# Second attention: where the projections, transposes and outputs of other batches stand in the order of a head, and when the second score row is made

### What does this kernel compute?

```python
def _L1_attn_ref(x, Wk, Wv, Wq, Wp, bp):
    scale = c ** (-0.5)
    k = x @ Wk
    v = x @ Wv
    q = jnp.einsum('btc,qcd->bqtd', x, Wq)
    wei = jnp.einsum('bqtd,bsd->bqts', q, k) * scale
    wei = jnp.where(causal, wei, -jnp.inf)
    wei = jax.nn.softmax(wei, axis=-1)
    out = jnp.einsum('bqts,bsd->btqd', wei, v)
    out = out.reshape(b, t, -1)
    return out @ Wp + bp
...
x = _layernorm(x + _L1_attn_ref(x, ...), axis=-1)
```

### What does the change do?

Each head has now at most two places for extra work. The first lies behind the transposed scores 1 and is followed by the second half of the weighing of head n-1; the second lies behind the transposed maxima and is followed by the first half of the weighing of head n. Extra work that stood in first and second place is dealt out anew over the heads: the outputs of batch b-1 go from heads 1 and 2 to heads 2 and 3, the transposes and projections of batch b+1 lie in heads 4 to 7. In heads without extra work in the first place, row 6 comes ahead of the weighing and of the transposed scores 2; rows 5 to 1 each come one group of transposed scores earlier than before. ScalarE's and VectorE's programs follow the same order, and on VectorE the normalising of the attention's output, the output's statistics and the extra work stand elsewhere in the head. No arithmetic is added or left out.

```diff
@@ -1318,22 +1318,26 @@
     def rows_of(n):
         return [("row", n, i) for i in reversed(range(NT))]
 
+    def first_extra(b, h):
+
+        if b and h in (2, 3):
+            return ("out", b - 1, 2 * h - 4)
+        if b + 1 < batches:
+            return {5: ("turned", b + 1, 1), 6: ("queries", b + 1, 1), 7: ("values", b + 1)}.get(h)
+
+    def second_extra(b, h):
+
+        if b == 0 and h == 0:
+            return ("queries", 0, 1)
+        if b and h in (2, 3):
+            return ("out", b - 1, 2 * h - 3)
+        if b + 1 < batches:
+            return {4: ("turned", b + 1, 0), 5: ("queries", b + 1, 0), 6: ("keys", b + 1)}.get(h)
+
     def slots_of(b, h):
-        rows = rows_of(HEADS * b + h + 1) if HEADS * b + h + 1 < TOTAL else [None] * NT
-        first, second = [], []
-        if h == 0:
-            first = [("queries", b, 1)]
-        if b and h in (1, 2):
-            first, second = [("out", b - 1, 2 * h - 2)], [("out", b - 1, 2 * h - 1)]
-        if b + 1 < batches:
-            if h == 5:
-                first, second = [("turned", b + 1, 0)], [("turned", b + 1, 1)]
-            if h == 6:
-                first, second = [("queries", b + 1, 0)], [("keys", b + 1)]
-            if h == 7:
-                first = [("values", b + 1)]
-        most = [("max", HEADS * b + h + 1)] if rows[0] else []
-        return [s for s in (*rows[:2], *first, *rows[2:4], *second, *rows[4:], *most) if s]
+        n = HEADS * b + h + 1
+        rows, most = (rows_of(n), ("max", n)) if n < TOTAL else ([None] * NT, None)
+        return [s for s in (rows[0], first_extra(b, h), *rows[1:], most, second_extra(b, h)) if s]
 
     order = [("turned", 0, 0), ("turned", 0, 1), ("queries", 0, 0), ("keys", 0), ("values", 0), *rows_of(0), ("max", 0)]
     for b in range(batches):
@@ -1707,43 +1711,46 @@
             for i in reversed(range(NT)):
                 row(0, i)
             transpose_max(0)
+            def extra(key):
...
+
             for n in range(TOTAL):
                 b, h = divmod(n, HEADS)
                 scores_T(n, 0)
                 row(n + 1, 7)
                 scores_T(n, 1)
-                if n:
+                if first_extra(b, h):
+                    extra(first_extra(b, h))
                     weigh(n - 1, 4, 7)
-                scores_T(n, 2)
-                row(n + 1, 6)
-                if h == 0:
-                    queries(b, 1)
-                if b and h in (1, 2):
-                    project_out(b - 1, 2 * h - 2)
-                if h == 5 and b + 1 < batches:
-                    turned(b + 1, 0)
-                if h == 6 and b + 1 < batches:
-                    queries(b + 1, 0)
-                if h == 7 and b + 1 < batches:
-                    values(b + 1)
+                    scores_T(n, 2)
+                    row(n + 1, 6)
+                else:
+                    row(n + 1, 6)
+                    if n:
+                        weigh(n - 1, 4, 7)
+                    scores_T(n, 2)
+                row(n + 1, 5)
                 scores_T(n, 3)
-                row(n + 1, 5)
+                row(n + 1, 4)
                 scores_T(n, 4)
-                row(n + 1, 4)
-                if b and h in (1, 2):
-                    project_out(b - 1, 2 * h - 1)
-                if h == 5 and b + 1 < batches:
-                    turned(b + 1, 1)
-                if h == 6 and b + 1 < batches:
-                    keys(b + 1)
+                row(n + 1, 3)
                 scores_T(n, 5)
-                row(n + 1, 3)
                 row(n + 1, 2)
+                row(n + 1, 1)
                 scores_T(n, 6)
-                row(n + 1, 1)
                 row(n + 1, 0)
                 scores_T(n, 7)
                 transpose_max(n + 1)
+                extra(second_extra(b, h))
                 weigh(n, 0, 1)
                 scores_T(n, 8)
                 weigh(n, 2, 3)
@@ -1820,26 +1835,20 @@
                 more = b + 1 < batches
                 for m in range(NB):
                     exponential(n, m)
-                    if more and h == 4 and m < NT:
+                    if more and h == 4 and m < 7:
                         normalise_x2(b + 1, m)
+                        if m == 6:
+                            normalise_x2(b + 1, 7)
                     if b and h == 7 and m < NT:
                         normalise_x3(b - 1, m)
-                    if m == 2:
-                        if h == 0:
-                            queries_high(b, 1)
-                        if more and h == 5:
-                            turned_high(b + 1, 0)
-                        if more and h == 6:
-                            queries_high(b + 1, 0)
+                    if m == 1:
+                        extra(first_extra(b, h))
                     if m == 3 and n:
                         copy_out(n - 1)
-                    if m == 4:
-                        if more and h == 5:
-                            turned_high(b + 1, 1)
-                        if more and h == 6:
-                            keys_high(b + 1)
-                    if m == 6:
+                    if m == 5:
                         check(n)
+                    if m == 7:
+                        extra(second_extra(b, h))
             copy_out(TOTAL - 1)
             for t in range(NT):
                 normalise_x3(batches - 1, t)
@@ -2027,55 +2036,50 @@
             for i in reversed(range(NT)):
                 row_max(0, i)
             max_rows(0)
+            def extra(key):
...
+
             for n in range(TOTAL):
                 b, h = divmod(n, HEADS)
                 more = b + 1 < batches
                 row_max(n + 1, 7)
-                if b and h == 1:
-                    for piece in range(len(OUT_PAIRS)):
-                        normalise(b - 1, 1, piece)
-                row_max(n + 1, 6)
-                if h == 0:
-                    queries_low(b, 1)
-                if b and h in (1, 2):
-                    output(b - 1, 2 * h - 2)
-                if more and h == 5:
-                    turned_low(b + 1, 0)
-                if more and h == 6:
-                    queries_low(b + 1, 0)
-                if more and h == 7:
-                    values_in(b + 1)
-                row_max(n + 1, 5)
-                row_max(n + 1, 4)
-                if b and h in (1, 2):
-                    output(b - 1, 2 * h - 1)
-                if more and h == 5:
-                    turned_low(b + 1, 1)
-                if more and h == 6:
-                    keys_low(b + 1)
-                for i in (3, 2, 1, 0):
+                extra(first_extra(b, h))
+                for i in reversed(range(7)):
                     row_max(n + 1, i)
                 max_rows(n + 1)
                 if b and h == 0:
                     invert(b - 1, 1)
-                if h == 4:
-                    invert(b, 0)
-                if h == 5:
+                if b and h == 1:
                     for piece in range(len(OUT_PAIRS)):
-                        normalise(b, 0, piece)
+                        normalise(b - 1, 1, piece)
                 if more and h < 4:
                     residual(b + 1, 2 * h)
                     residual(b + 1, 2 * h + 1)
-                if more and h == 3:
-                    statistics_x2(b + 1)
+                if h == 4:
+                    invert(b, 0)
+                if b and h == 4:
+                    output_stats(b - 1, 0, NT // 2)
                 if b + 2 < batches and h == 4:
                     plan(b + 2)
-                if b and h == 3:
-                    output_stats(b - 1, 0, NT // 2)
-                if b and h == 4:
+                if b and h == 5:
                     output_stats(b - 1, NT // 2, NT)
                 if b and h == 6:
                     statistics_x3(b - 1)
+                if h == 7:
+                    for piece in range(len(OUT_PAIRS)):
+                        normalise(b, 0, piece)
+                extra(second_extra(b, h))
+                if more and h == 3:
+                    statistics_x2(b + 1)
                 compare(n)
             b = batches - 1
             invert(b, 1)
```

More of the change, by code:

```diff
@@ L1709, in _ @@
             transpose_max(0)
+            def extra(key):
+                if key and key[0] == "out":
+                    project_out(*key[1:])
+                if key and key[0] == "turned":
+                    turned(*key[1:])
+                if key and key[0] == "queries":
+                    queries(*key[1:])
+                if key and key[0] == "keys":
+                    keys(*key[1:])
+                if key and key[0] == "values":
+                    values(*key[1:])
             for n in range(TOTAL):
@@ L1810, in check @@
                 nc.scalar.activation(check_round[:, n % 2], checked[:, n % 2], ACT.Copy).then_inc(check_hi, 1)
+            def extra(key):
+                if key and key[0] == "turned":
+                    turned_high(*key[1:])
+                if key and key[0] == "queries":
```

(14 more changed lines are left out.)

### Where does the old version spend its time?

The page is one execution under the profiler, slowest core; times in us unless marked ns, Lnnn a source line. Parts: engine busy times, 40 slices in busy tenths (PEclk is TensorE's granted clock), DMA queues, the critical chain, the costliest instruction groups (busy, mean ns, idle before and its releaser), DMA issues. The chain is left out here.

```text
span 2207.4 us, 32001 instructions
## 1 busy us (share of the span) xinstructions
PE 1867.1 (85%) x10886; PEld 1506.1 (68%) x10887; DVE 1188.3 (54%) x2753; ACT 665.9 (30%) x1166; POOL 373.0 (17%) x312
## 2 busy tenths in 40 slices
PE   5888727888998993798989989927999999999996
PEld 4778617888988993555555555526778878878885
DVE  2566625666666756474666755623445445455353
ACT  2323212222222231253444443515222132122121
POOL 0032242222221103313040010001011011011010
PEclk9989858999999996799989999968999999999998
DMA  4112133221222212333243223225100000000000
GB/s 153 58 57 91 46 112 121 79 74 44 75 78 74 76 43 89 92 83 100 61 117 84 67 46 82 71 78 171 45 10 10 10 20 10 10 19 10 10 10 11
DMA packets 80398, 137.82 MB, mean 62 GB/s; under 512 B 10928, under 2 KB 60464, under 8 KB 78640
## 3 DMA queue, kind: packets, MB, share of 16 engines
q1 hardware_dynamic: 60768, 87.95, 13.8%
q0 software_dynamic: 9472, 38.97, 5.3%
q10 hardware_dynamic: 10064, 9.70, 1.2%
HBM read 84.68 MB, written 34.73 MB: 54 GB/s over the span
## 5 line engine op out<-in xcount | busy, mean ns | idle before, releaser
L1248 ACT ACTIVATE eh<-epsH,ebias 128x256 f32<-128x256 f32 x288 | 137.0, 476 | 407.5 <-PE epsH L1212 353.8
L192 PE MATMUL fmm<-fha,fh 128*128 128x512 f32 x1024 | 245.5, 400 | 11.7 <-ACT fh L287 6.2
L1938 DVE TENSOR_REDUCE mnmax<-mS 128x1 f32<-128x1024 f32 (+7 forms) x256 | 186.8, 755 | 114.9 <-PE mS L1637 111.4
L1768 ACT ACTIVATE mprob<-mST 128x512 f32<-128x512 f32 x288 | 171.7, 597 | 246.6 <-PE mST L1664 189.3
L192 PE MATMUL fmm<-fhb,fh 128*128 128x512 f32 x1024 | 242.1, 396 | 1.7 <-ACT fh L287 1.7
L192 PEld LDWEIGHTS fmm<-fha,fh 128*128 128x128 f32 x1024 | 193.1, 190 | 64.0 <-ACT fh L287 6.6
L192 PEld LDWEIGHTS fmm<-fhb,fh 128*128 128x128 f32 x1024 | 191.6, 188 | 48.2 <-ACT fh L287 2.2
L327 ACT ACTIVATE fg<-fmm,fscl 128x512 f32<-128x512 f32 x128 | 88.4, 690 | 385.8 <-PE fmm L192 385.8
L277 POOL TENSOR_TENSOR fha<-fg,fha 128x512 fp32r<-128x512 f32 x64 | 82.6, 1291 | 591.7 <-ACT fha L297 591.7
L1660 PE MATMUL mST<-mq_rows,mk_rows 128*128 128x256 f32 (+3 forms) x480 | 161.6, 392 | 7.0 <-DMA mq_rows<-mnmT_lo 3.4
L1273 DVE TENSOR_TENSOR eh_lo<-eh,eh_hi 128x256 fp32r<-128x256 f32 x288 | 157.3, 546 | 9.9
(11 more groups left out here) (280 smaller groups left out, 4039.9 us busy)
## 6 DMA issues: line engine op xcount, KB each, us to landing
first_expert<-expert_weights_dram POOLq DMA_DIRECT2D x8, 2048.0 KB, 8.1
mchecked<-ffn_weights_dram SPq DMA_DIRECT2D x32, 352.0 KB, 3.1
fstaged<-ffn_weights_dram SPq DMA_DIRECT2D x20, 512.0 KB, 3.8
ex<-slots_dram SPq DMA_DIRECT2D x37, 256.0 KB, 2.7
results_dram<-ey ACTq DMA_DIRECT2D x37, 256.0 KB, 2.1
mq_rows<-mq_hi SPq DMA_DIRECT2D x64, 128.0 KB, 2.3
axs<-xT_dram SPq DMA_DIRECT2D x4, 1024.0 KB, 6.6
axin<-x_dram SPq DMA_DIRECT2D x4, 1024.0 KB, 6.0
```

The lines of the kernel that those rows point to most:

```text
L192: last = nc.tensor.matmul(ps, w, rhs[q][:, k, :], start=(k == 0 and q == 0), stop=(k == K - 1 and q == parts - 1))
L1248: nc.scalar.activation(h[:, m % 4], psH[m % 4][:], ACT.Relu, bias=bias[:, b, m:m + 1]).then_inc(h_act, 1)
L1768: nc.scalar.activation(prob[n % 2][:, m * BANK:(m + 1) * BANK], ST[(NB * n + m) % 2][:], ACT.Exp).then_inc(ex, 1)
L1938: nc.vector.tensor_reduce(nmax[n % 2][:, PLACE[i]:PLACE[i] + 1], s[:, :(i + 1) * P], X, ALU.max, negate=True).then_inc(s_free, 1)
```

### How long did it take before?

| what | value |
|---|---|
| time, median of 3 runs | 2203.27 us (2201.72 to 2209.92) |
| the profiled execution's own time | 2209.06 us |
| its span in the trace | 2207.4 us |
| TensorE busy, whole span | 1867.1 us (85%) |
| ScalarE, high part of one transpose (L1781) or query projection (L1785) | 1024 ns |
| ScalarE, the two copies of a key projection (L1790, L1791) | 1021 and 1011 ns |
| VectorE, low part of a transpose (L1913) or query projection (L1918) | 1226 and 1224 ns |
| VectorE, one row maximum (L1938), mean of all widths | 779 ns |
| TensorE, one output projection of two tiles (L1695, 8 matmuls) | 1.97 us |

### What did the forecast say?

The prediction took TensorE to bound the heads, busy for 474 of 522 us. It summed 22 us of idle time and 16 us of clock to 38 us, so 2203 - 38 = 2165 us, between 2142 and 2190.

### Did it help?

Run time went down by 1.5%.

The changed kernel takes 2169.61 us (median of 4 runs, 2168.10 to 2172.78); the kernel before took 2202.49 us beside it. The ratio is 0.9848, with a 95% interval of 0.982 to 0.9876: 32.9 us less. The span of the profiled execution is 2169.2 us, against 2207.4 us before.

What follows compares the result with a forecast made beforehand.

Steps and rivals of the forecast that it cites:

- TensorE bounds the heads: In the heads TensorE is the limit: busy for 474 of 522 us, against VectorE's 322 and ScalarE's 239.
- A weighing, a group of transposed scores and a row cover the copy and the subtraction: Between a projection and the next row needing its bank, this work covers about 2.7 us, hiding nearly all of 26.6 us.
- The idle term: TensorE's idle time in the heads, some 48 us, falls by 22 us as waits for low parts and output projections are hidden.
- the wait for the maxima: In the heads, a part of TensorE's idle time that the prediction said stays; it gave no size for it.
- The clock term: Over the heads, granted clock 0.93: about half the idle time preceding its drops goes, counted as 16 us gained.
- The bound of 37 us: Most that a full clock could give back over the heads: 0.07 x 522 = 37 us.
- The way to the other side: On ScalarE, moved copies delay exponentials: 49 us of waits instead of 24, time about 2228 us; chance of slower 0.05.

### Why the prediction came out right, and which terms were off

The main cause: the change puts a weighing, which needs none of the two shared score banks, behind each transpose and projection, so that TensorE works while ScalarE copies the high part and VectorE subtracts the low one. The waits for these low parts fell from 24.2 us to 1.8 us, and with them gone the granted clock over the heads rose from 0.93 to 0.97. Together the heads became 36.5 us shorter and the kernel 32.9 us faster (2202.5 to 2169.6 us); 38 us and 2165 us had been forecast. That the sum came so close is in part luck, since its two terms missed in opposite directions.

That this is the cause, and not the earlier score rows or the new distribution over the heads by itself, three runs show, all against about 2206 us for the kernel before beside them. With the extra work in its new places and the score rows in their old ones the kernel took 2163.2 us. With the earlier rows alone it took 2208.4 us, 0.15% more than before. With the change's distribution but the extra work behind the weighings instead of ahead of them it took 2223.3 us, in part because the row maxima came late there too.

Step by step:

- **"TensorE bounds the heads."** Right. After the change TensorE is busy for 458 us of 491.5 us, VectorE for 319 us and ScalarE for 241 us, and no wait for either of these two is longer than 1.9 us.
- **A weighing, a group of transposed scores and a row cover the copy and the subtraction (about 2.7 us).** Right but for 0.3 us: behind the transposes and query projections in the first place of a head waits of some 0.3 us are left, and none behind the keys or in the second place. The 2.7 us themselves were not measured. The forecast that this would hide nearly all of 26.6 us (24.2 us of waits for low parts and 2.4 us of output projections) held; 1.8 us remain.
- **The idle term, counted at 22 us.** This is the step that missed: TensorE's idle time fell by 14.3 us only (47.7 to 33.4 us). The prediction took "the wait for the maxima", that of a head's first transposed scores for the DMA that brings them the row maxima, for something that stays as it is. It grew from 3.4 us to 15.1 us, for the earlier rows bring the maxima forward against SyncE's queue, in which their DMA stands behind the copies of a finished head's output and of a later head's queries, and the first of these wait for ScalarE's copy of the finished accumulator. With that copy one exponential earlier and nothing else changed, the wait was 4.1 us and the time 2159.8 us; with the score rows back in their old places it was 5.1 us. The second new wait, 5.8 us, is that of the transposes, now at the end of the head in which ScalarE still normalises their input; no run tried to take it away.
- **The clock term, counted at 16 us.** Too small: the same matmuls were busy for 22.2 us less. The bound of 37 us took 7% of the whole stretch; 7% of the 474 us in which TensorE was busy is 33 us. That the clock hangs on these waits was a guess from one head, in which a weighing matmul took 1.12 us after a wait of 1.32 us. It was shown by filling the old kernel's waits with idle matmuls: the clock rose from 0.93 to 0.96, the weighing in that head took 0.64 us, and the time fell by 6.6 us although the program had 102 matmuls more and no dependency less. Its other matmuls were busy for 13 to 17 us less than before, so these waits account for more than half of the 22.2 us; where the rest comes from stays open. Nor does the clock simply follow the sum of TensorE's idle time: it was 0.93 with 47.7 us idle before, 0.97 with 33.4 us in the change, but 0.89 with 49.0 us where the extra work came behind the weighings, and 0.96 with 22.5 us where the accumulator's copy came one exponential earlier. The Trainium skill, in "TensorE: Matmul & The Clock Gate", section "A second HAM failure mode: psum-queue depth-cycling", tells of another kernel in which short idle times between groups of matmuls that go round the PSUM banks make the clock swing between its two levels. This case agrees, with 0.93 against 0.96 once the waits for such a bank were filled.
- **The way to the other side, copies that hold up the exponentials.** It did not happen: TensorE's wait for exponentials to free a bank of transposed scores went from 3.3 us to 2.0 us.

The two misses, 22 foreseen against 14.3 and 16 against 22.2, nearly cancel in the sum (38 foreseen, 36.5 in the heads).

### What carries over to other kernels?

Where two engines must handle a result before its bank comes free, put work that needs no such bank directly behind it, and price the idle time twice: as idle time, and as what the lower clock costs the matmuls behind it. Before an item is brought forward, look at the queue that its result goes into next; here the maxima came earlier but their DMA gained less, until the copy that the queue waited for came earlier too. If a change has two parts, time each alone: here the earlier score rows by themselves cost a little (2208.4 us against 2205.9 us), and in the whole they seem to have taken away some of what the new places had won (2169.6 us with them, 2163.2 us without). No run had both the old rows and the earlier copy of the accumulator.

### What did the runs show of the hardware that was not expected?

- Waits of little more than a microsecond were followed by the lower clock: after 1.32 us of idling a weighing matmul took 1.12 us in place of 0.64 us, some 4 us later. The granted clock was 0.50 from 1195 to 1197 us, the lower of the two levels (1.2 of 2.4 GHz), and full from 1185 to 1194 us and from 1198 us on; with idle matmuls in that wait it stayed full:

```profile
1195.00:1196.00 1.00, 1.00 (x6) 0.79 (x5) 0.72 (x2) 0.92 (x2) 0.00 (x0) 0.50 0.62 139
...
1198.00:1200.00 2.00, 2.00 (x14) 0.99 (x12) 1.90 (x5) 0.18 (x1) 0.54 (x2) 1.00 0.28 45
```

- Useless work can pay: 102 idle matmuls in the waits made the kernel 6.6 us faster (ratio 0.9963 to 0.9982). No dependency had gone; the useful matmuls were busy for 13 to 17 us less over the heads, at a granted clock of 0.96 in place of 0.93.
- A small DMA can be late by the issuing alone: SyncE's queue spent 0.57 to 0.69 us on each DMA around the maxima's, which was issued 2.31 us after its matmul where those ahead of it had to wait, and 1.45 us after it where they could go earlier; over the heads the wait for it was 15.1 us and 4.1 us.
